# Attention times a gated low-rank MLP on one core: parts of q and k by way of a DRAM scratch, maxima on SyncE's queue, a new order

## The chip, the cores and the metric

One core of a Trainium2 chip. The metric is the device time of one execution of the kernel in microseconds (us); lower is better. All inputs and the output are float32 arrays in the chip's DRAM.

## What is computed

`x` is 4 x 256 x 512 (batches, tokens, features). Cut to what matters:

```python
xn = layernorm(x)
q, k, v = split(xn @ qkv_w + qkv_b, 3)         # 32 heads of 16
q, k = rope(q), rope(k)
scores = q @ k.T / 4 + causal_mask             # 256 x 256 for each batch and head
ctx = softmax(scores) @ v
s = ctx @ out_w + out_b
gates = softmax(top2(xn @ router_w.T))         # 4 experts
delta = sum_e gates_e * (xn @ A_e.T @ B_e.T) * 4
out = x + s * silu(delta)
```

## The kernel before

The work is cut into batches (4), tokens in halves of 128 (`t`), and heads in units of four. There are eight units to a batch, so 32 in all, and two neighbouring units are a pair.

**One order for all engines.** The string `TURNS` (L38) is a list of steps, written out by hand or by a planner. `plan` (L77) turns it into `ORDER`, numbering the steps of a kind. Each engine has a program of its own (`sp`, `pool`, `act`, `dve`, `pe`) that walks through `ORDER` and issues its own instructions for each step, with waits on semaphores. So `TURNS` sets for each engine the order of its instructions, and engines run ahead of each other as far as semaphores let them. SyncE's queue (`sp`) also works in order: a DMA that waits for a semaphore holds all DMAs behind it.

**The steps of a batch.**
- `ln_stats`, `ln_apply`, `xt`: statistics, normalisation, four TensorE transposes, and a split of the result into a rounded part `x_hi` (ScalarE, L469) and the rest `x_lo` (VectorE, L614).
- `weights` (six for q, k, v, A and router; two for `out_w`): ScalarE rounds a landed piece to `w_hi` (L462), VectorE or GpSimd (POOL) writes the rest to `w_lo` (L600, L405). The raw pieces lie in the memory of `stack`.
- `proj.b.t.c.j`: the product of batch `b`, half `t`, column group `c` (0 is q, 1 is k, 2 and 3 are v, the experts' A and the router), in four steps `j`: 0 and 1 are rounded times rounded (L802), 2 and 3 the two cross terms (L804, L805). q and k get the bias by one more matmul of `pick_rows` and `bias_rows` (L812). A q or k group is 13 matmuls of 512 columns, a v group 12 of 292 or 288.
- rope for q and k: two products on VectorE (L626, L628) and a sum on POOL (L410).
- `qkt`: four transposes of q or k (L818); ScalarE rounds the result to bf16 (L478) and VectorE takes the rest (L661).
- `mid`: the rest is split again into a second and a third bf16 part (ScalarE L486, POOL L419). `parts` then holds three parts of q and three of k for a batch; there is one such buffer.
- `stack.b.u`: SyncE copies the parts of unit `u` into `stack` with six DMAs, one for each pair of parts (0,0), (0,1), (0,2), (1,0), (1,1), (2,0) (L345). In `stack` the six pairs lie below each other in 96 partitions, so that one matmul over 96 partitions gives a score in nearly float32 precision. `stack` holds one batch; `stack.b.u` waits until `tt` has read unit `u` of the batch before.
- `row`, `seed`, `rmax`: scores with the query in the partition (L834), on a bank that ScalarE first fills with the causal mask (L515); VectorE takes the maximum of each row (L671). There are three such blocks to a unit, 96 in all.
- `msplit`, `mt`: the maxima of a pair are split into three bf16 parts on POOL, transposed (L844), copied by ScalarE to `m_rows` (L501) and brought by a DMA on ScalarE's own queue (L506) into partitions 96 to 98 of `stack`, against minus ones there.
- `tt`: transposed scores less the maxima (L861, 99 partitions), exponential on ScalarE (L526), causal mask on POOL (L439). There are again three to a unit.
- `pv`, `ov`: probabilities times v with a column of ones (L885), copied to `o_t` (L537). Then `otok`, `ctxt` (transposes, division by the sum), `wo` (the output product), `gate_a`, `gate_b`, `gmt`, `delta` (gates and experts), and the last multiplications; SyncE stores the result (L355, L352).

Three PSUM banks (`misc_bank`) are shared in turn by everything but `row`, `tt` and `pv`; `row` and `tt` have two banks each.

**Buffers and waits around the change.** The first split of the next batch writes `parts` anew, so ScalarE waits there until all eight units' DMAs of the batch before have landed (L474 to L477). At the start SyncE loads two halves of `x`, two weight pieces, then waits for VectorE's split of the bias, sends it by two DMAs into `bias_rows` (L319), loads `v_bias` and the rope table, and then the other four weight pieces (L314).

Of the kernel before, what the change touches and what calls it, by code (L numbers as in the profile page):

```python
# [43 lines left out]
experts proj.1.0.0.012 weights row*2 rmax*2 proj.1.0.1.3 proj.1.0.2.0 row rmax proj.1.0.2.1 seed proj.1.0.0.3
stack.0.6 proj.1.0.2.23 row rmax seed row rmax seed msplit row proj.1.1.1.0 rmax seed proj.1.1.1.1 gate_b
weights proj.1.1.1.2 mt row*2 rmax*2 proj.1.1.1.3 seed proj.1.1.0.01 row rmax seed proj.1.1.0.2 tt row*2 tt*2
rmax*2 seed msplit row rmax seed ln_apply proj.1.1.0.3 tt*3 row rmax mt row*2 rmax seed ln_apply rmax xt seed
proj.1.1.2.0123 row rmax tt*2 row rmax stack.0.7 msplit qkt*2 proj.1.1.3.0 mid*2 proj.1.1.3.123 qkt*2 pv seed
row rmax mid*2 gmt row rmax seed tt*2 xt proj.2.0.0.01 mt row rmax row ov tt*2 seed stack.1.0 rmax proj.2.0.0.23
proj.2.1.1.01 seed tt row rmax tt msplit proj.2.1.1.2 stack.1.1 tt*2 row*2 rmax seed stack.1.2 rmax seed  # L50
proj.2.1.1.3 mt row rmax pv ov ln_stats tt*2 row rmax row rmax seed*2 otok.0.0.0 otok.0.0.1 proj.2.1.0.01 tt row
rmax tt msplit proj.2.1.0.2 row*2 rmax*2 seed*2 proj.2.1.0.3 tt*2 row rmax mt ln_stats stack.1.3 proj.2.0.1.012
row*2 stack.1.4 pv rmax*2 ln_apply seed*2 tt*2 row rmax msplit delta*2 ov row tt row rmax*2 tt proj.2.0.1.3
# [23 lines left out]
def plan(NB, NU):  # L77
# [10 lines left out]
    for kind in ("msplit", "mt", "pv", "ov"):  # L88
        kinds[kind] = [(s,) for s in range(NB * NU // 2)]
# [16 lines left out]
def bass_attention_times_silu_lora(nc, x, w_all, bias, w_out, experts_b, rope, out):  # L106
# [34 lines left out]
    with ExitStack() as ctx:  # L141
# [823 lines left out]
```

## Time and profile before

| | |
|---|---|
| median of 2 runs | 231.25 us (230.23 to 232.28) |
| the profiled execution | 231.81 us |
| its span, first to last instruction | 230.0 us |
| TensorE (PE) busy | 205.7 us, 89% |
| VectorE (DVE) busy | 162.2 us, 71% |
| ScalarE (ACT) busy | 140.5 us, 61% |
| GpSimd (POOL) busy | 125.6 us, 55% |
| DMA | 22.30 MB, mean 97 GB/s |
| TensorE's granted clock | full throughout |

The profile is of one execution. PE is TensorE's matmuls, PEld its weight loads, SPq and ACTq the DMA queues of SyncE and ScalarE. Ends of matmuls are modelled: two that overlap are both counted as busy until their ends. Issues of DMAs don't count as busy time of an engine.

### The profile page before, as it was taken

To read this page: it belongs to the slowest core of one execution; us is meant where nothing else is said; L and a number is where in the kernel's file an instruction comes from. 1 tells how busy PE (TensorE), PEld (TensorE's weight loads), DVE (VectorE), ACT (ScalarE), POOL (GpSimd) and SP (SyncE) were. 2 spreads that over 40 slices of the span, in tenths; PEclk is the share of its full clock that TensorE was granted. 3 is DMA by queue.
4 is the path that set the end of the run, shared out by engine and by line. 5 is a ranking of instruction groups with operands and counts; after the bars stand their busy time and mean duration, and the time that the engine had idled before them with its cause. 6 is when DMAs were issued, how large, how long until landed. Compare 5 with 4: busy or idle time off the path is not lost.

```text
span 230.0 us, 5609 instructions
## 1 busy us (share of the span) xinstructions
PE 205.7 (89%) x1920; PEld 163.8 (71%) x1920; DVE 162.2 (71%) x364; ACT 140.5 (61%) x278; POOL 125.6 (55%) x237
## 2 busy tenths in 40 slices
PE   7679789989779999999899999589989979899993
PEld 7447688767667676779697878388877658677672
DVE  5666477898955687897748789567768659962552
ACT  2462532545859755686965686559677777867510
POOL 7209981467729564765645563718742635656401
PEclk9999999999999999999999999999999999999999
DMA  6899105555520455554034546530454555301102
GB/s 181 253 404 338 53 14 103 104 96 104 107 37 3 76 99 105 102 94 92 0 58 82 103 84 134 92 58 0 80 133 87 105 118 104 86 3 48 50 0 91
DMA packets 15818, 22.30 MB, mean 97 GB/s; under 512 B 5167, under 2 KB 5423, under 8 KB 15791
## 3 DMA queue, kind: packets, MB, share of 16 engines
q1 hardware_dynamic: 14686, 21.62, 41.7%
q10 hardware_dynamic: 1104, 0.34, 0.6%
q8 instruction: 16, 0.26, 0.5%
q14 instruction: 12, 0.09, 0.1%
HBM read 7.00 MB, written 2.10 MB: 40 GB/s over the span
## 4 chain that ended last, share of the span: by engine, by line
SPq 52%; PE 18%; DMA 9%; POOL 8%; ACT 5%; issue 5%; DVE 2%; DVEq 0%; ACTq 0%
SPq L345 49%; DMA stack<-parts 4%; POOL parts L419 3%; DMA stack<-in_w_all 3%; PE o_bank L885 3%; POOL w_lo L405 2%; POOL qk_rot L410 2%; PE t_bank L861 2%; ACT parts L478 2%; PE misc_bank L761 2%; PE misc_bank L763 2%; PE misc_bank L762 2%; ACT parts L486 2%; DMA o_t<-in_bias 1%; PE row_bank L834 1%
## 5 line engine op out<-in xcount | busy, mean ns | idle before, releaser
L671 DVE TENSOR_REDUCE mx<-row_bank 128x4 f32<-128x512 f32 x96 | 63.7, 686 | 16.7 <-PE row_bank L834 16.3
L439 POOL TENSOR_SCALAR_AFFINE_SELECT probs<-probs 128x256 f32<-128x256 f32 (+1 forms) x96 | 45.4, 485 | 41.0 <-ACT probs L526 39.2
L526 ACT ACTIVATE probs<-t_bank 128x512 f32<-128x512 f32 x96 | 52.9, 596 | 14.5 <-PE t_bank L861 14.2
L515 ACT ACTIVATE row_bank<-row_seed 128x512 f32<-128x512 bf16 x64 | 38.0, 602 | 21.7 <-DVE mx L671 20.6
L804 PE MATMUL misc_bank<-w_lo,x_hi 128*128 128x512 f32 (+2 forms) x128 | 44.1, 356 | 0.0
L805 PE MATMUL misc_bank<-w_hi,x_lo 128*128 128x512 f32 (+2 forms) x128 | 42.7, 345 | 0.0
L834 PE MATMUL row_bank<-stack 96*128 96x128 bf16 x384 | 33.8, 220 | 8.8 <-DMA stack<-parts 6.9
L834 PEld LDWEIGHTS row_bank<-stack 96*128 96x128 bf16 x384 | 24.2, 97 | 16.2 <-DMA stack<-parts 9.0
L802 PE MATMUL misc_bank<-w_hi,x_hi 128*128 128x512 f32 (+2 forms) x128 | 31.3, 363 | 3.8 <-ACT x_hi L469 1.8
L861 PE MATMUL t_bank<-stack 99*128 99x256 bf16 (+1 forms) x256 | 31.5, 247 | 0.7 <-ACT probs L526 0.6
L410 POOL TENSOR_TENSOR qk_rot<-qk_rot,rope_sin_part 128x512 f32<-128x512 f32 x16 | 20.4, 1279 | 13.3 <-DVE rope_sin_part L628 13.2
L804 PEld LDWEIGHTS misc_bank<-w_lo,x_hi 128*128 128x128 f32 x128 | 24.1, 188 | 3.0 <-DVE w_lo L600 0.7
L805 PEld LDWEIGHTS misc_bank<-w_hi,x_lo 128*128 128x128 f32 x128 | 24.1, 189 | 2.2
L802 PEld LDWEIGHTS misc_bank<-w_hi,x_hi 128*128 128x128 f32 x128 | 20.2, 189 | 7.5 <-ACT x_hi L469 1.8
L885 PE MATMUL o_bank<-probs,v_ones 128*17 128x128 f32 (+1 forms) x512 | 23.9, 327 | 0.0
L861 PEld LDWEIGHTS t_bank<-stack 99*128 99x128 bf16 x256 | 18.3, 98 | 7.7 <-issue 6.8
L419 POOL TENSOR_TENSOR parts<-part_rest,parts 128x512 bf16<-128x512 f32 x16 | 18.3, 1166 | 8.7 <-ACT parts L486 8.7
L885 PEld LDWEIGHTS o_bank<-probs,v_ones 128*17 128x17 f32 x512 | 13.2, 97 | 8.8 <-issue 1.2
L661 DVE TENSOR_TENSOR part_rest<-misc_bank,parts 128x512 f32<-128x512 f32 x16 | 10.7, 687 | 9.6 <-ACT parts L478 5.4
L478 ACT ACTIVATE parts<-misc_bank 128x512 bf16<-128x512 f32 x16 | 8.8, 597 | 11.5 <-PE misc_bank L818 6.6
L448 POOL TENSOR_TENSOR fin<-fin,xs 128x512 f32<-128x512 f32 x7 | 9.0, 1280 | 10.1 <-DVE fin L745 10.1
L626 DVE TENSOR_TENSOR qk_rot<-misc_bank,rope_t 128x512 f32<-128x512 f32 x16 | 11.0, 686 | 4.4 <-PE misc_bank L812 4.3
(109 smaller groups left out, 325.1 us busy)
## 6 DMA issues: line engine op xcount, KB each, us to landing
stack<-parts SPq DMA_DIRECT2D x192, 64.0 KB, 2.3
stack<-in_w_all SPq DMA_DIRECT2D x4, 512.0 KB, 6.4
out<-fin SPq DMA_DIRECT2D x7, 256.0 KB, 2.4
xs<-in_x SPq DMA_DIRECT2D x3, 512.0 KB, 10.4
stack<-in_w_all SPq DMA_DIRECT2D x2, 580.0 KB, 8.0
probs<-in_w_out SPq DMA_DIRECT2D x2, 512.0 KB, 10.1
xs<-in_x SPq DMA_DIRECT2D x2, 256.0 KB, 3.1
v_bias<-in_bias SPq DMA_DIRECT2D x1, 256.0 KB, 4.5
```

Source lines behind the costliest of these rows:

```text
L345: sp.dma_start(stack[D * slot:D * (slot + 1), :, 4 * u:4 * u + 4, :], parts[D * u:D * (u + 1), qp:4 + kp:3 + kp - qp, :, :]).then_inc(stac ...
L419: pool.tensor_tensor(pw[:, 2, :, :], rest, pw[:, 1, :, :], ALU.subtract).then_inc(parts_ready, 1)
L439: pool.affine_select(out=own, in_=own, compare_op=ALU.is_ge, fill=0.0, base=0, pattern=[[0, heads], [1, P]], channel_multiplier=-1).then_i ...
L515: nc.scalar.activation(row_bank[n % 2][:, :], row_seed[:, :], ACT.Copy).then_inc(row_seeded, 1)
L526: nc.scalar.activation(probs[:, n % NPR, :], t_bank[n % 2][:, :], ACT.Exp, scale=SCALE).then_inc(exp_done, 1)
L671: dve.tensor_reduce(m[:, o:o + 4, (2, 0, 1)[i]], row_bank[n_ % 2][:, :].rearrange("p (h n) -> p h n", h=4), AX.X, ALU.max).then_inc(row_ma ...
L802: pe.matmul(bank, x_hi[:, t, k, :], w_hi[:, k, c0:c1], start=(k == 0), stop=False)
L804: pe.matmul(bank, x_hi[:, t, k, :], w_lo[:, k, c0:c1], start=False, stop=False)
L805: last = pe.matmul(bank, x_lo[:, t, k, :], w_hi[:, k, c0:c1], start=False, stop=(k == KC - 1 and c >= 2))
L834: last = pe.matmul(row_bank[n % 2][:, h * P:(h + 1) * P], stack[0:96, 0, 4 * u + h, t * P:(t + 1) * P], stack[0:96, 1, 4 * u + h, kb * P:( ...
L861: last = pe.matmul(bank[:, j, :], stack[0:99, 1, 4 * u + h, kb * P:(kb + 1) * P], stack[0:99, 0, 4 * u + h, q0:S], start=(j == 0), stop=Tr ...
L885: last = pe.matmul(o_bank[32 * h:32 * h + D + 1, j * S + kb * P:(j + 1) * S], v_ones[:, b % 2, kb, 8 * h + 2 * g + j, :], probs[:, n % NPR ...
```

## The change

- For each batch there is a DRAM tensor `spill[b]`, laid out as (6 pair slots, 64, q or k, 2, 1024). New steps `spill.b.w.i` write part `i` of q (`w` = 0) or k (`w` = 1) to each slot that uses it: three DMAs for part 0, two for part 1, one for part 2, of 256 KB each.
- `stack.b.g` now fills a pair of units `g` (four to a batch) by one DMA of 96 x 8 KB from `spill[b]`. It waits for all twelve spills of its batch and for `tt` of the same pair in the batch before.
- So that a pair's rows are contiguous, the columns of q, k and their bias are permuted on the host (`by_unit`), and the rope products use a view with the unit innermost. `stack` is laid out by pair.
- ScalarE's first split of a batch now waits for the spills of the batch before to land, q and k apart.
- The rows of maxima go out in new steps `mrow` on SyncE's queue instead of ScalarE's.
- Bias rows: three small DMAs on ScalarE's queue bring the bias straight from DRAM into `bias_raw`; ScalarE rounds it, VectorE subtracts (now the rounded value less, with a `pick_rows` of -1 for it), in two `bias` steps. SyncE's queue no longer stops for it. The rope table moves to ScalarE's queue, `v_bias` to after the weights.
- The minus ones go out in four DMAs instead of two; some memsets move.
- `TURNS` is new as a whole.

The core of the diff:

```diff
 TURNS = """
-bias ln_stats*2 ln_apply weights ln_apply xt weights*2 proj.0.0.0.01 xt weights proj.0.0.0.2 weights
-proj.0.0.0.3 proj.0.0.1.0123 proj.0.1.0.0 weights proj.0.1.0.123 proj.0.1.1.0123 qkt*2 mid*2 qkt*2 mid
...
+ln_stats seed ln_stats weights*4 ln_apply weights ln_apply weights xt ln_stats xt proj.0.1.0.0 ln_stats ln_apply
+proj.0.0.1.012 bias*2 proj.0.0.0.01 proj.0.1.0.123 proj.0.0.0.23 proj.0.0.1.3 proj.0.1.1.0 ln_apply
+proj.0.1.1.123 qkt mid proj.0.0.3.0123 qkt*2 proj.0.0.2.0123 mid*2 qkt spill.0.0.0 spill.0.0.1 spill.0.1.0 xt
+mid spill.0.1.2 proj.0.1.3.0123 gate_a spill.0.0.2 ln_stats proj.0.1.2.0123 xt gate_b proj.1.0.1.01 ln_stats
+weights spill.0.1.1 stack.0.0 proj.1.0.1.23 proj.1.1.3.01 proj.1.0.0.0123 proj.1.1.3.23 proj.1.0.3.01 row rmax
...
-        stack = sb("stack", [P, 2, H, S], BF16)
+        stack = sb("stack", [P, NG, 2, 8, S], BF16)
...
+        PAIRS = ((0, 0), (0, 1), (0, 2), (1, 0), (1, 1), (2, 0))
+        spill = [nc.dram_tensor(f"spill{b}", (len(PAIRS), P // 2, 2, 2, 4 * S), BF16, kind="Internal").ap()
+                 for b in range(NB)]
...
-                if i == 1:
-                    sp.wait_ge(bias_split, 1)
-                    sp.wait_ge(bias_zeroed, 1)
-                    for row, part in enumerate((bias_hi, bias_lo)):
-                        sp.dma_start(bias_rows[row:row + 97:32, 0:E].rearrange("c (p j) -> c p j", j=BC).bitcast(F32),
-                                     part).then_inc(bias_rows_in, 16)
+                if i == NWQ - 1:
                     sp.dma_start(v_bias[:, :], bias[0:1, 2 * E:3 * E].broadcast_to([P, E])).then_inc(v_bias_in, 16)
-                    sp.dma_start(rope_t[:, :, :, :], rope.rearrange("(t p) a d -> p t a d", p=P)).then_inc(rope_in, 16)
...
+                if kind == "spill":
+
+                    _, b, w, i = step
+                    sp.wait_ge((qh_ready, mid_ready, parts_ready)[i], 4 * b + 3 + w)
+                    for slot, pair in enumerate(PAIRS):
+                        if pair[w] == i:
+                            sp.dma_start(spill[b][slot, :, w, :, :],
+                                         parts[:, 3 * w + i, :, :].rearrange("p g s -> p (g s)")).then_inc(spilled[w], 16)
                 if kind == "stack":
 
-                    _, b, u = step
-                    sp.wait_ge(parts_ready, 4 * (b + 1))
+                    _, b, g = step
+                    for w in range(2):
+                        sp.wait_ge(spilled[w], 96 * (b + 1))
                     if b:
 
-                        sp.wait_ge(t_full, 3 * (NU * (b - 1) + u + 1))
-                    for slot, (qp, kp) in enumerate(((0, 0), (0, 1), (0, 2), (1, 0), (1, 1), (2, 0))):
-                        sp.dma_start(stack[D * slot:D * (slot + 1), :, 4 * u:4 * u + 4, :],
-                                     parts[D * u:D * (u + 1), qp:4 + kp:3 + kp - qp, :, :]).then_inc(stack_in[u], 16)
+                        sp.wait_ge(t_full, 3 * (NU * (b - 1) + 2 * g + 2))
+                    kept = spill[b].rearrange("s (d g) a u n -> s d g (a u n)", g=NG)
+                    sp.dma_start(stack[0:96, g, :, :, :].rearrange("p a h s -> p (a h s)"),
+                                 kept[:, :, g, :]).then_inc(pair_in[g], 16)
+                if kind == "mrow":
+
+                    s = step[1]
+                    b, g = s // NG, s % NG
+                    wait_misc_read(sp, ("mt", s))
+                    if b:
+                        sp.wait_ge(t_full, 3 * (NU * (b - 1) + 2 * g + 2))
+                    sp.dma_start(stack[96:99, g, 0, :, :], m_rows[:, s % 2, :]).then_inc(m_in[s % 2], 16)
...
-            act.dma_start(bias_raw, bias.rearrange("o (p j) -> (o p) j", p=P)).then_inc(bias_in, 16)
+            act.wait_ge(bias_zeroed, 1)
+            for c, row in ((0, 0), (0, 1), (1, 1)):
+                act.dma_start(bias_raw[row:row + 97:32, c, :], bias.rearrange("o (r e) -> (o r) e", e=E)).then_inc(bias_in, 16)
+            act.dma_start(rope_t[:, :, :, :], rope.rearrange("(t p) a d -> p t a d", p=P)).then_inc(rope_in, 16)
...
                 if kind == "qkt":
                     _, b, t, w = step
                     wait_misc_full(act, step)
-                    if b and nth[step] % 4 == 0:
-
-                        for u in range(NU):
-                            act.wait_ge(stack_in[u], 96 * b)
+                    if b and t == 0:
+
+                        act.wait_ge(spilled[w], 96 * b)
...
                     nc.scalar.activation(m_rows[:, s % 2, :], misc(step)[0:48, 0:64].bitcast(BF16),
                                          ACT.Copy).then_inc(misc_freed(step), 1)
-                    wait_misc_read(act, step)
-                    if b:
-                        act.wait_ge(t_full, 3 * (NU * (b - 1) + 2 * g + 2))
-                    act.dma_start(stack[96:99, 0, 8 * g:8 * g + 8, :], m_rows[:, s % 2, :]).then_inc(m_in[s % 2], 16)
...
-                    pe.wait_ge(stack_in[u], 96 * (b + 1))
+                    pe.wait_ge(pair_in[u // 2], 16 * (b + 1))
```

The new order's places that the prediction counts: `stack.1.0`, `stack.2.0` and `stack.3.0` stand one step or a few before the first `row` of their batch, and the last `mid` of a batch stands 14.5, 17.6 and 8.3 us of TensorE work before it (counted in the list with the durations of TensorE's steps). Of the 16 `mrow` steps, 10 come directly behind a `stack` step in SyncE's list.

## Rows read from the trace of the kernel before

**Rows 1.** The page: span.

```profile
span 230.0 us, 5609 instructions
```

**Rows 2.** The page: the chain that ended last, shares by engine.

```profile
SPq 52%; PE 18%; DMA 9%; POOL 8%; ACT 5%; issue 5%; DVE 2%; DVEq 0%; ACTq 0%
```

**Rows 3.** The same chain in order of time: start us, us, what.

```profile
32.54 0.69 SPq L345
...
64.39 2.34 DMA stack<-parts
...
71.62 2.29 POOL parts L419 x2
74.55 1.41 SPq L345
```

**Rows 4.** Instructions by line, TensorE: busy us, mean ns | idle before, by releaser.

```profile
L834 PE MATMUL row_bank<-stack 96*128 96x128 bf16 x384 | 33.8, 220 | 8.8 <-DMA stack<-parts 6.9 <-DVE mx L671 1.7
L834 PEld LDWEIGHTS row_bank<-stack 96*128 96x128 bf16 x384 | 24.2, 97 | 16.2 <-DMA stack<-parts 9.0 <-issue 6.0
...
L818 PE MATMUL misc_bank<-ident,qk_rot 128*128 128x128 f32 x64 | 9.2, 277 | 4.6 <-DVE part_rest L661 3.1 <-POOL qk_rot L410 1.5
...
L818 PEld LDWEIGHTS misc_bank<-ident,qk_rot 128*128 128x128 f32 x64 | 7.0, 140 | 6.0 <-DVE part_rest L661 3.9 <-DVE rope_sin_part L628 1.1 <-issue 0.8
```

**Rows 5.** The chain in order of time, 111 to 125 us.

```profile
111.03 0.23 PE row_bank L834 x4
111.26 0.44 PE misc_bank L818 x4
...
112.25 0.13 PE misc_bank L804
...
113.33 1.43 PE o_bank L885 x32
...
119.11 0.23 PE misc_bank L804
...
125.23 0.24 PE t_bank L861 x4
```

**Rows 6.** Timeline: start us, us, engine line op, [idle before <-releaser].

```profile
7.87 1.06 ACT L462 ACTIVATE w_hi<-stack 128x1024 fp32r<-128x1024 f32 x1 [5.35 <-DMA stack<-in_w_all]
...
9.46 0.73 PE L802 MATMUL misc_bank<-w_hi,x_hi 128*128 128x512 f32 x2 [1.55 <-ACT x_hi L469]
...
17.45 1.18 ACT L462 ACTIVATE w_hi<-stack 128x1160 fp32r<-128x1160 f32 x1 [0.31 <-DMA stack<-in_w_all]
...
24.37 0.39 PE L812 MATMUL misc_bank<-bias_rows,pick_rows 128*128 128x512 f32 x1
...
38.61 0.40 PE L834 MATMUL row_bank<-stack 96*128 96x128 bf16 x4
...
202.70 0.61 PE L834 MATMUL row_bank<-stack 96*128 96x128 bf16 x8
...
225.88 0.39 PE L765 MATMUL misc_bank<-bias_rows,pick_rows 128*128 128x512 f32 x1
```

**Rows 7.** The page: DMA issues, count, KB each, median us from issue to landing.

```profile
stack<-parts SPq DMA_DIRECT2D x192, 64.0 KB, 2.3
...
out<-fin SPq DMA_DIRECT2D x7, 256.0 KB, 2.4
xs<-in_x SPq DMA_DIRECT2D x3, 512.0 KB, 10.4
```

**Rows 8.** Windows: busy us of each engine, PEclk, DMA share, GB/s.

```profile
10.00:20.00 10.00, 8.61 (x36) 5.78 (x36) 7.78 (x11) 5.20 (x6) 2.79 (x2) 1.00 1.04 389
```

**Rows 9.** One line: duration of ScalarE's DMA issues, ns min/median/max.

```profile
L506 ACTq DMA_DIRECT2D stack<-m_rows x16: 728/729/1487, 52.4 to 207.1; - x16
```

**Rows 10.** One line: duration of the rope's second product, ns min/median/max.

```profile
L628 DVE TENSOR_TENSOR rope_sin_part<-misc_bank,rope_t x16: 669/680/681, 17.7 to 145.0; 128x512 f32<-128x512 f32 x16
```

**Rows 11.** The page: ScalarE's DMA queue, packets, MB, share of 16 engines.

```profile
q10 hardware_dynamic: 1104, 0.34, 0.6%
```

More of the change, by code:

```diff
@@ L44 @@
[L44 to L53, printed above, removed]
@@ new lines @@
+rmax msplit weights stack.0.1 row rmax proj.1.1.0.3 row rmax gmt seed*2 proj.1.1.1.0 row rmax proj.1.1.1.12 row
+rmax row rmax seed proj.1.1.1.3 seed row stack.0.2 row rmax msplit rmax mt qkt*2 proj.1.0.2.0 seed
+proj.1.0.2.123 row rmax mid*2 row rmax mt qkt seed qkt mrow xt tt mid*2 stack.0.3 tt row rmax row rmax ln_stats
+seed proj.1.1.2.01 experts proj.1.1.2.2 seed proj.1.1.2.3 proj.2.0.0.012 tt mrow row xt row rmax msplit tt
+spill.1.0.0 tt rmax proj.2.0.0.3 tt*2 row proj.2.0.1.0 spill.1.0.1 spill.1.0.2 seed rmax seed proj.2.0.1.12 row
@@ new lines @@
+rmax tt proj.2.0.1.3 tt spill.1.1.1 row tt row mt rmax*2 qkt pv seed row seed ov spill.1.1.0 rmax spill.1.1.2
+stack.1.0 tt*2 row rmax msplit ln_stats qkt seed row rmax delta*2 mrow seed tt pv ov mt row tt rmax row rmax
+seed stack.1.1 proj.2.1.0.01 row otok.0.0.0 tt mrow rmax tt row proj.2.1.0.2 rmax msplit seed ctxt.0.0.0 tt*2
+row*2 rmax*2 seed*2 proj.2.1.0.3 tt*2 row rmax mid pv ov row*2 rmax*2 mid seed mt stack.1.2 seed proj.2.1.1.01
+mrow tt*2 row rmax proj.2.1.1.2 row tt row rmax seed msplit rmax tt stack.1.3 seed proj.2.1.1.3 row tt*2
@@ new lines @@
+proj.3.0.2.3 seed row tt rmax tt otok.1.1.0 row gmt tt row rmax*2 ctxt.0.1.1 seed*2 pv row rmax msplit mt
+spill.3.1.1 ctxt.0.1.0 tt*2 spill.3.1.2 stack.3.0 otok.1.0.1 row*2 rmax seed rmax otok.1.1.1 mrow tt wo.0.1.012
+seed row ov mt rmax tt row tt rmax stack.3.1 seed mrow wo.0.1.3 ctxt.1.0.0 row rmax tt*2 seed row rmax msplit pv
+ov row rmax row tt seed rmax seed proj.3.0.3.0123 mt mrow tt row tt rmax row rmax seed proj.3.1.3.012 gate_b
+proj.3.1.3.3 tt*2 row stack.3.2 row rmax*2 ctxt.1.0.1 tt seed pv ov msplit row rmax row rmax tt*2 seed*2 delta
@@ L74 @@
+ctxt.3.0.1 wo.3.0.123 ctxt.3.1.0 ctxt.3.1.1 delta wo.3.1.0123
 """
@@ L78, in plan @@
     kinds = {
-        "weights": [(0, i) for i in range(8)], "bias": [(0,)], "experts": [(0,)],
+        "weights": [(0, i) for i in range(8)], "bias": [(0,), (1,)], "experts": [(0,)],
     }
@@ L379, in _ @@
             for c, row in enumerate((0, 32, 96)):
[L380 removed]
+                link(pool.memset(pick_rows[row:row + 2, c, :].bitcast(F32), 1.0))
+                pool.memset(pick_rows[row:row + 1, c, :].bitcast(F32), -1.0).then_inc(picks_ready, 1)
                 pool.wait_ge(picks_ready, c + 1)
```

117 lines of the change are left out of this document (57 added, 60 removed).

## The prediction

> **What bounds the kernel now.** I read the page's head first, then the chain that ended last, then the lines with their idle time, and last the timeline at the places where the chain turns.
>
> TensorE is busy for 205.7 us (the table above) of a span of 230.0 [rows 1]. This is modelled time, in which matmuls overlap, so the share of 89% does not say how much is left to gain. The chain names another resource: 52% of it is SyncE's queue, nearly all on L345, where the stack is filled [rows 2]. In order of time the chain shows one cycle. From 32.54 us SyncE issues the 48 copies of batch 0; the last one lands at 66.7, so one issue takes (64.39 - 32.54) / 48 = 0.66 us. Only then may ScalarE overwrite `parts`; the splits of batch 1 end at 73.9, and SyncE starts again at 74.55 [rows 3]. That is a turn of 42 us for a batch, and there are three of them, between a head of 32.5 us and a tail.
>
> How much of the span is lost by this must be counted in TensorE's own work. Its pieces as the chain spaces them are: a `row` step 0.23 us, four fp32 transposes 0.44, a 292-column matmul 0.13, a `pv` step 1.43, a `tt` step 0.23, a 512-column matmul 0.23 [rows 5]. Times the counts in the order: 96 rows and 96 tt (44.2), 16 pv (22.9), 16 q or k products of 13 matmuls (47.8), 16 v products of 12 (25.5), 40 groups of four transposes (17.6), 32 wo steps (23.9), and 9 for what is left (ctxt, delta, gmt, mt). Together 191 us. The first product starts at 9.46, the last matmul ends at 226.3, and 3.7 us follow it [rows 6]. So 216.8 us hold 190.6 us of work and 26.2 us are lost. Split by the order's own list:
> - 9.46 to the first row at 38.61: 29.1 us for 23.1 of work, 6.0 lost.
> - to the last row, which ends at 203.1: 164.5 for 146.1, 18.4 lost.
> - to 226.3: 23.2 for 21.4, 1.8 lost.
>
> **The change part by part.**
>
> *The stack's transfers.* Per batch 48 copies of 64 KB go. In come 12 spills of 256 KB (a part of q or k is written 3, 2 and 1 times, to each pair slot that uses it), 4 loads of 96 x 8 KB = 786 KB, and 4 rows of maxima from ScalarE's queue: 20 issues for 48. At 0.66 us each this is 13 us for 32, in each cycle of 42. With `parts` free once the spills have landed, and a DRAM buffer for each batch, the refill no longer waits for the end of the loads: the cycle of rows 3 is broken. What is late next is TensorE itself and its hand-overs.
> How much of the middle's 18.4 us goes? TensorE's matmul rows show 6.9 us idle on the stack's copies and 3.1 us of transposes waiting behind the overwritten `parts`, 10.0 in all; its weight loads show 9.0 and 3.9, 12.9 in all [rows 4]. Below that lies nothing gained, if another wait takes each place; above it the whole 18.4. I take the middle of the two readings, 11.5. Left are 6.9 us, or 6.4 for the new middle, which holds 135.9 us of work instead of 146.1.
>
> *The round trip through DRAM.* An `out` store of 256 KB to DRAM lands in 2.4 us, a 64 KB copy within SBUF in 2.3 [rows 7], so a spill costs no more in latency. No load of 786 KB is shown. In the busiest stretch the queues moved 389 GB/s [rows 8]; a store carries 0.7 us of that, leaving 1.7 fixed, so a load takes 1.7 + 786/389 = 3.7 us. Bounds: 2.3 us (the small copy) and 10.4 (the 512 KB loads of `xs`, which stood behind the weights [rows 7]). I take 3.7, as little else is in the queue then. From the last split of a batch to its first row: 3 or 4 spills issued (2.6), landing 2.4, issue 0.6, load 3.7, together 9.3 us. It was 6 x 0.66 + 2.3 = 6.2.
> For batch 0, see the head. For batch 1 and 2 the new order has 14.5 and 17.6 us of TensorE work between the last `mid` step and the first row, against a need of 9.3 plus the split itself (POOL 1.15, ScalarE about 0.6): covered. For batch 3 it has 8.3 against 10.4, as only three spills are left: 2.1 us open.
>
> *The rows of maxima* leave ScalarE's queue, where each issue held ScalarE 0.73 us, 16 times, once 1.49 [rows 9]: 12.4 us of ScalarE, mostly beside other work. I count it at nothing beyond the wait times above (bounds 0 and -3), and SyncE's 16 issues are in the 20 above. [...]
>
> *The head.* Today SyncE stops after two weights for the bias rows and issues the other four behind them; ScalarE's last rounding of q/k/v weights starts at 17.45, on landing. But TensorE starts its products at 9.46, between the weights [rows 6]. The new order has ScalarE round all six weights before `xt`. All are issued by about 5 us. The first lands at 7.87, the second with it or up to 1 us later (both were issued first today too), and the other 2.23 MB at 389 GB/s 5.7 us after that: 14.2. Rounding takes 1.18, `x_hi` 0.6: products start at 16.0 (14.7 if the engines stream without a gap from 3 us on, 16.7 if the second weight is a full transfer later). So 6.5 us are given back at the start. In return the head is denser, with 30.0 us of work ahead of the first row, 0.9 of it before 16.0. TensorE reaches the first row at 16.0 + 29.1 = 45.1. The data path: four q/k products end at 28.1; from the last one to the start of the copies took 24.8 to 32.54 = 7.7 us today [rows 3, 6]; plus 9.3 is 45.1. Both are due together; for their friction I add 1.0 us. The first row comes 7.5 us later than now, with 6.5 us more of work done.
>
> *Bias rows, rope, POOL's start.* Three small ScalarE-queue DMAs, a 1024-element memset, one more rounding and subtraction of 0.6 to 0.7 us lie in the first 16 us, in which ScalarE and VectorE wait for weights: nothing, 0 to +1.4 us without that cover. The rope's product reads permuted columns with the same 512 elements as the 680 ns form today [rows 10], whose inner view is also broken up: same price (from -0.1 to +0.7 us each, were it twice as slow; 32 of them, a third on the path: up to 7.5).
>
> *The sum.* 16.0 + 29.1 + 1.0 + 135.9 + (6.4 + 2.1) + 25.1 of work after the last row + 1.8 lost there as now + 3.7 = 221.1 us of span. The profiled execution took 231.81 for its span of 230.0, so 1.8 lie around it: **222.9 us**, 3.8% under that execution and 3.6% under the median of 231.25, from which it is 0.56 away.
>
> **Rivals.**
>
> *A. No gain: the copies were never what held TensorE.* If the middle keeps its loss rate, 18.4 x 0.93 = 17.1 us, then 212.6 + 17.1 + 1.8 = 231.5 us (212.6 is the sum without the middle's loss). For it: 12.9 of 18.4 is put down to waits that appear when an order was made around them, and the tail of the chain between 110 and 125 us is pure TensorE. Against: a turn of 42 us is the sum of 32 of issues, 2.3 of landing and 7.9 of splits to within 0.2 us, with no room for anything else.
>
> *B. The waits vanish altogether.* With the start at 14.7, no friction in the head and 3 us lost in the middle: 212.6 - 1.3 - 1.0 + 3 + 1.8 = 215.1 us. For it: ScalarE's 12 us, and the stretch from 111.0 to 125.2 on the chain is TensorE's without a gap. Against: the two row banks and the three shared banks stay as they are, and so do the hand-overs through them.
>
> [...]
> [...]
>
> **How the numbers follow.** The forecast holds 0.50 (its own range 218 to 227), A 0.20, B 0.18, C 0.12. A measurement of this kernel tells about 2% from no change, that is 226.6 and 235.9 us. Faster: 0.45 of the forecast, all of B and 0.03 of A's lower side, 0.66. Same: the rest of the forecast and of A, 0.22. Slower: C, 0.12. The range goes from B to beyond A and leaves C out: 215 to 235.
>
> **What would show it.** Right: SyncE's queue issues about 80 DMAs and no longer leads the chain; TensorE's first product starts near 16 us and the first row near 46; a load lands in under 4.5 us; TensorE's idle time on the stack's DMA falls under 4 us, half of it in batch 3; the last row comes near 190. The head is wrong if the first row comes after 49. [...] A first row at 46 with a last row near 199 and no DMA waits would be A.

## The result and the profile after

The changed kernel takes 234.66 us (median of 11 runs), the kernel before 230.78 in the same comparison (10 runs); the ratio is 1.0201, with a 95% interval of 1.0153 to 1.0248. It is slower, by about 2%, with an interval clear of 1, and the forecast of 222.9 us is missed; the time lies just inside the range's upper end of 235. Here and below, medians are of all executions of a kernel, and ratios of those within 1.5% of its fastest.

The profiled execution took 237.44 us for a span of 235.7, 2.8 us over the median, at a mean granted clock of 0.949 against 1.000 before; the other executions of the same kernel were granted 0.943 to 0.963. What is said below of half clock is read with that in mind: its places are shown, its length differs between executions. Line numbers below are those of the changed kernel: L342 the spills, L353 the loads, L362 the rows of maxima, L856 `row`, L883 `tt`, L824/826/827 the products, L840 the fp32 transposes.

The page of the kernel after: span, TensorE and its granted clock in 40 slices of 5.9 us, the chain by engine.

```profile
span 235.7 us, 5472 instructions
...
PE   7318999987999988999999999999599899999983
...
PEclk9955999997999997999999999999799999999999
...
PE 65%; DMA 14%; ACT 6%; DVE 5%; SPq 5%; POOL 2%; issue 1%; DVEq 0%; ACTq 0%; POOLq 0%
```

Against [rows 2] SyncE's queue has fallen from 52% of the chain to 5%, and TensorE leads it. What the change was to remove is gone. But in slices 2 and 3 TensorE is nearly idle, and slices 3 and 4 show half clock (5 of 10); three later slices, 10, 16 and 29, show lower clocks again.

The timeline of the head: TensorE, then ScalarE, VectorE and GpSimd, each by itself.

```profile
16.41 2.33 PE L807 MATMUL misc_bank<-ident,xn 128*128 128x128 f32 x8 [8.22 <-DVE xn L631]
19.43 0.79 PE L824 MATMUL misc_bank<-w_hi,x_hi 128*128 128x512 f32 x1 [0.69 <-ACT x_hi L497]
```

```profile
8.27 1.28 ACT L537 ACT_TABLE_LOAD   x1 [8.27 <-PE row_bank L794]
...
10.10 6.00 ACT L490 ACTIVATE w_hi<-stack 128x1024 fp32r<-128x1024 f32 x6
```

```profile
11.18 4.63 DVE L622 TENSOR_TENSOR w_lo<-stack,w_hi 128x1024 fp32r<-128x1024 f32 x4 [6.00 <-ACT w_hi L490]
15.72 0.54 DVE L631 TENSOR_SCALAR xn<-xs,ln_mv,ln_rs 128x512 f32<-128x512 f32 x1
17.03 0.55 DVE L631 TENSOR_SCALAR xn<-xs,ln_mv,ln_rs 128x512 f32<-128x512 f32 x1 [0.76 <-POOL ln_rs L414]
```

```profile
16.42 0.57 POOL L414 TENSOR_TENSOR ln_rs<-ln_ve,neg_half 128x1 f32<-128x1 f32 x1 [10.08 <-DVE xn L631]
```

This is a chain through four engines. The `seed` step is second in the new order, so ScalarE loads its table and seeds a row bank behind TensorE's opening, and rounds the first weight at 10.10, where [rows 6] have 7.87. VectorE's four `w_lo` stand in the queue ahead of `xn`: the first waits 6.00 us for its rounding, and the four then take 4.63; GpSimd's second `ln_rs` waits for the first `xn`; TensorE's transposes of x wait for `xn` and start at 16.41 after 8.22 us of idleness; the products come at 19.43, against 9.46 before.

The chain in order of time, from the last product for q and k to the first row.

```profile
33.86 0.24 PE misc_bank L834
...
37.79 0.61 SPq L342
...
44.32 0.60 SPq L342
44.96 3.52 DMA spill<-parts
48.55 5.73 DMA stack<-spill
54.32 0.62 PE row_bank L856 x8
```

All twelve spills of the batch are issued in a row, one every 0.65 us (11 of them make the 7.2 us up to 44.96), the last lands in 3.52, the load in 5.73: 16.5 us from the first spill to the first row. The pace is about that of the issues: the 64 KB copies of the kernel before left one every 0.66 us too [rows 3], and a spill's issue takes 0.52 to 0.63 us even with nothing else under way (p1 below). But 12 x 262 KB in 7.8 us is also 403 GB/s, and the busiest windows of 2 us move hardly more (405 GB/s from 12 to 14 us in the kernel before, 406 from 10 to 12 in the changed one, 408 there in e4), so the transfers are hardly faster. GpSimd's timeline has the last split of the batch:

```profile
41.76 1.17 POOL L440 TENSOR_TENSOR parts<-part_rest,parts 128x512 bf16<-128x512 f32 x1 [0.71 <-ACT parts L513]
```

It ends at 42.93, and four of the twelve spills are issued behind it, the first at 43.02.

Windows of TensorE's clock: us, busy (instructions) of PE, PEld, DVE, ACT, POOL, granted clock, DMA share, GB/s.

```profile
16.40:24.30 7.90, 7.07 (x20) 5.23 (x21) 3.48 (x8) 1.71 (x3) 7.74 (x9) 0.50 0.83 261
...
88.00:92.00 4.00, 2.76 (x15) 2.51 (x16) 2.20 (x5) 1.45 (x4) 2.26 (x8) 0.69 0.78 196
...
166.00:171.00 5.00, 2.71 (x18) 2.55 (x19) 2.32 (x6) 1.18 (x3) 1.18 (x5) 0.70 0.20 55
```

The timeline of TensorE's rows that waited, and the groups of instructions by line that answer to [rows 4].

```profile
54.32 0.62 PE L856 MATMUL row_bank<-stack 96*128 96x128 bf16 x8 [2.42 <-DMA stack<-spill]
...
89.24 0.42 PE L856 MATMUL row_bank<-stack 96*128 96x128 bf16 x4 [1.97 <-DMA stack<-spill]
...
168.29 1.03 PE L856 MATMUL row_bank<-stack 96*128 96x128 bf16 x8 [2.59 <-DMA stack<-spill]
```

```profile
L856 PE MATMUL row_bank<-stack 96*128 96x128 bf16 x384 | 35.2, 226 | 8.4 <-DMA stack<-spill 8.1 <-ACT row_bank L537 0.2
L883 PE MATMUL t_bank<-stack 99*128 99x256 bf16 (+1 forms) x256 | 32.7, 249 | 0.0
```

The first rows of batches 0, 1 and 3 find no stack (2.42, 1.97 and 2.59 us; with 1.13 us for a later load of batch 3, 8.1 in all), and with each goes a stretch of lower clock (0.50 granted from 56 to 58, from 90 to 92 and from 168 to 171 us): eight row matmuls take 1.03 us at 168.29 and 0.62 at 54.32. No `tt` waits at all. The page's DMA issues, which answer to [rows 7]:

```profile
spill<-parts SPq DMA_DIRECT2D x48, 256.0 KB, 2.9
stack<-spill SPq DMA_DIRECT2D x16, 768.0 KB, 5.4
```

**Where the 14.6 us between 221.1 and 235.7 of span are.** First row 54.3 for 46.1: 8.2 us. From there to the end of the last row at 204.7 it takes 150.4 us for 144.4 (135.9 of work and 8.5 lost): 6.0 us. From there to the end 31.0 us for 30.6 (25.1 + 1.8 + 3.7): 0.4 us.

### The profile page after: what moved, and what is told of

It reads as the page before. It is cut to its first block, busy times and chain, and to the rows that moved or that the text cites. A ratio compares the mean times of both kernels' runs of the same rounds, so it can differ in the third digit from the quotient of the medians.

```text
span 235.7 us, 5472 instructions
## 1 busy us (share of the span) xinstructions
PE 211.7 (90%) x1920; PEld 171.8 (73%) x1920; DVE 163.1 (69%) x363; ACT 140.9 (60%) x279; POOL 126.1 (54%) x240
## 4 chain that ended last, share of the span: by engine, by line
PE 65%; DMA 14%; ACT 6%; DVE 5%; SPq 5%; POOL 2%; issue 1%; DVEq 0%; ACTq 0%; POOLq 0%
DMA stack<-spill 9%; PE row_bank L856 8%; PE o_bank L907 8%; PE t_bank L883 7%; PE misc_bank L824 7%; PE misc_bank L826 6%; PE misc_bank L827 6%; DMA spill<-parts 5%; SPq L342 4%; PE misc_bank L783 3%; PE misc_bank L784 3%; PE misc_bank L785 3%; PE row_bank L794 3%; PE misc_bank L916 3%; DVE w_lo L622 2%; PE misc_bank L840 2%
## 5 line engine op out<-in xcount | busy, mean ns | idle before, releaser
L693 DVE TENSOR_REDUCE mx<-row_bank 128x4 f32<-128x512 f32 x96 | 62.9, 685 | 20.3 <-PE row_bank L856 20.0
L548 ACT ACTIVATE probs<-t_bank 128x512 f32<-128x512 f32 x96 | 53.7, 597 | 11.3 <-PE t_bank L883 10.9
L826 PE MATMUL misc_bank<-w_lo,x_hi 128*128 128x512 f32 (+2 forms) x128 | 44.4, 358 | 0.0
L827 PE MATMUL misc_bank<-w_hi,x_lo 128*128 128x512 f32 (+2 forms) x128 | 43.6, 351 | 0.0
L856 PE MATMUL row_bank<-stack 96*128 96x128 bf16 x384 | 35.2, 226 | 8.4 <-DMA stack<-spill 8.1
L856 PEld LDWEIGHTS row_bank<-stack 96*128 96x128 bf16 x384 | 25.4, 100 | 16.8 <-DMA stack<-spill 9.0
L824 PE MATMUL misc_bank<-w_hi,x_hi 128*128 128x512 f32 (+2 forms) x128 | 32.6, 379 | 1.1 <-ACT x_hi L497 0.7
L883 PE MATMUL t_bank<-stack 99*128 99x256 bf16 (+1 forms) x256 | 32.7, 249 | 0.0
L824 PEld LDWEIGHTS misc_bank<-w_hi,x_hi 128*128 128x128 f32 x128 | 21.8, 202 | 3.7 <-ACT x_hi L497 1.1
L883 PEld LDWEIGHTS t_bank<-stack 99*128 99x128 bf16 x256 | 19.0, 99 | 5.1 <-issue 4.0
L807 PE MATMUL misc_bank<-ident,xn 128*128 128x128 f32 x32 | 5.6, 313 | 8.4 <-DVE xn L631 8.2
```

Source lines behind the costliest of these rows:

```text
L548: nc.scalar.activation(probs[:, n % NPR, :], t_bank[n % 2][:, :], ACT.Exp, scale=SCALE).then_inc(exp_done, 1)
L693: dve.tensor_reduce(m[:, o:o + 4, (2, 0, 1)[i]], row_bank[n_ % 2][:, :].rearrange("p (h n) -> p h n", h=4), AX.X, ALU.max).then_inc(row_ma ...
L824: pe.matmul(bank, x_hi[:, t, k, :], w_hi[:, k, c0:c1], start=(k == 0), stop=False)
L826: pe.matmul(bank, x_hi[:, t, k, :], w_lo[:, k, c0:c1], start=False, stop=False)
L827: last = pe.matmul(bank, x_lo[:, t, k, :], w_hi[:, k, c0:c1], start=False, stop=(k == KC - 1 and c >= 2))
L856: last = pe.matmul(row_bank[n % 2][:, h * P:(h + 1) * P], stack[0:96, u // 2, 0, 4 * (u % 2) + h, t * P:(t + 1) * P], stack[0:96, u // 2, ...
```

## The experiments

Theory H: the new order of the head, and the round trip of batch 0 through DRAM behind it, give back what the middle gains. Rivals: the load is slowed by its pitch in DRAM, or runs on only six of the 16 DMA engines, as many as its view has slots, an assumption of the author's (L); the half clock is the loss (W); SyncE's queue, now with the maxima, is the loss (Q); the open reloads of batches 1 and 3 are (R). Rival C of the prediction, the slower kernel, is the six engines of L and the maxima of Q together. All ratios are to the kernel before, measured on the same chip.

**p1_loads: the transfers by themselves.** One execution; one transfer at a time on SyncE's queue, each waited for; the whole computation is left out.

```
t[0:96, 0:4096] <- the load's own view            # 6 slots x 16 x 8 KB, twice
t[0:96, 0:4096] <- 96 rows of 8 KB end to end
t[:, 0:3072]    <- the same bytes to 128 partitions
t[:, 0:4096]    <- 1 MB to 128 partitions
t[0:96, 0:4096] <- z[0:96, 0:4096]                # within SBUF
```

> A kernel that computes nothing: it stores and loads zeros, each DMA after the last has landed. First the spills' stores (256 KB, 128 rows of 2 KB), then the load of a pair (768 KB, 96 partitions of 8 KB) in the layout of the changed kernel and from DRAM rows that lie end to end, then the same bytes to 128 partitions, in pieces of 4 and 2 KB, 64 partitions, 1 MB, and within SBUF. If the load of 5.4 us is slow for its pitch in DRAM (32 KB between the rows of neighbouring partitions, 512 KB between slots), the end-to-end load lands in 3.7 to 4.2 us. If it is the 96 partitions or the 8 KB pieces, the end-to-end load takes 5.4 us too, and 128 partitions or smaller pieces take under 4.5. If it runs on six engines, its rate is 6/16 of the best one, and the DMA share in its window stays under 0.4. If 5.4 us is just what 768 KB cost, all take about the same.

The timeline of SyncE's queue (start us, us the issue takes); since each waits for the last, the distance of two starts is the time of one.

```profile
54.31 0.33 SPq L46 DMA_DIRECT2D t<-spill  x1
59.36 0.31 SPq L47 DMA_DIRECT2D t<-spill  x1
64.36 0.30 SPq L48 DMA_DIRECT2D t<-flat  x1
69.28 0.34 SPq L49 DMA_DIRECT2D t<-flat  x1
73.55 0.32 SPq L50 DMA_DIRECT2D t<-spill  x1
...
98.35 0.35 SPq L55 DMA_DIRECT2D t<-flat  x1
103.10 0.61 SPq L56 DMA_DIRECT2D t<-z  x1
108.24 0.33 SPq L57 DMA_DIRECT2D t<-spill  x1
```

The window of the first load: its length, clock, the mean busy share of the 16 DMA engines, GB/s.

```profile
54.31:59.36 5.05, 0.00 (x0) 0.00 (x0) 1.00 0.60 156
```

The load of the change takes 5.0 us (L46, L47), the same bytes end to end 4.9 (L48), to 128 partitions 4.3 (L49), within SBUF 5.1 (L56). Asked for in smaller pieces (L50 to L52) it takes 5.2 to 5.3, and to partitions 32 to 127 (L57) 5.3. So neither the pitch (5.0 for 4.9) nor DRAM (5.0 for 5.1) costs anything here. Nor did the load run on six engines: they would be 6/16 or 0.38 of the 16 at most, and the share is 0.60. L is wrong. 1 MB to 128 partitions takes 4.8 us (L55), less than 786 KB to 96. So this size and form took 5.0 with nobody else about, where the forecast had 3.7.

**e2_head: x transposed between the first weights.** One line of the order differs; it also moves the first `seed` behind the fourth weight.

```
-ln_stats seed ln_stats weights*4 ln_apply weights ln_apply weights xt ln_stats xt proj.0.1.0.0 ...
+ln_stats*2 ln_apply*2 weights xt weights xt weights*2 seed weights*2 ln_stats proj.0.1.0.0 ...
```

> The changed kernel with the first steps in another order: both normalisations and transposes come between the first weights, as in the kernel before, and the first seed after the fourth weight. Theory head: products start near 9 us in place of 19.4, the clock does not fall, the first row comes 5 to 9 us earlier, and the run is 5 to 8 us shorter than the changed kernel (227 to 230 us). Theory middle: the new order loses as much later whatever the start, and the run is shortened by under 3 us.

231.24 us, ratio 0.9955 (0.9892 to 1.0017). The products start at 10.4 us and the first row at 49.0 in place of 54.3. By the ratios (1.0201 less 0.9955, of 230.8) the order of the head alone is worth 5.7 us, as much as the whole loss and 1 us more; the executions spread from 227.6 to 235.5 us, and by the medians alone it is 3.4. In order of time the round trip of batch 0 is as long as in the changed kernel: first spill 32.38, first row 49.0, 16.6 us.

The profiled execution of the change overstates its head somewhat. e3 below has the same head, and its products start earlier:

```profile
17.95 2.93 PE L821 MATMUL misc_bank<-w_hi,x_hi 128*128 128x512 f32 x6 [0.69 <-ACT x_hi L489]
```

Its first row stands at 51.8. TensorE's 32 opening transposes took 5.13 us there and 6.62 in the changed kernel's execution, and the seed, the roundings and x wait behind them. So 2.8 to 5.3 us of the first row's delay are the order's. What the seed's place and x's place are worth apart is not separated here; b1 has x's alone.

**b1_head: the kernel before with x behind the weights, as in the change.** Its moves stay within SBUF, and its first `seed` stays where it was.

```
-bias ln_stats*2 ln_apply weights ln_apply xt weights*2 proj.0.0.0.01 xt weights proj.0.0.0.2 weights ...
+bias ln_stats*2 weights*4 ln_apply weights ln_apply weights xt*2 proj.0.0.0.0123 ...
```

> The kernel before, with one thing changed: the order of its head, in which the first five weights stand ahead of both transposes of x, as in the changed kernel, and nothing of its moves through SBUF. Theory 'the head of the change costs by itself': its first product starts at 17 to 19.5 us in place of 9.5, a stretch at half clock follows it, and the time is 5 to 8 us over the kernel before's, at 1.02 to 1.035 of it. Rival 'before, SyncE's moves set the end, and the head has slack': the first product is as late, but the time is within 2 us of before. The answer tells how much of what the moves through DRAM gave the head took back.

(Five weights stand ahead of the last `ln_apply`, and all six ahead of both `xt`.)

240.98 us, ratio 1.0413 (1.0357 to 1.0469): 9.6 us slower, more than either theory said. TensorE's timeline shows the same picture as in the changed kernel: the transposes wait for `xn`.

```profile
16.59 1.08 PE L785 MATMUL misc_bank<-ident,xn 128*128 128x128 f32 x4 [9.93 <-DVE xn L609]
19.43 1.11 PE L785 MATMUL misc_bank<-ident,xn 128*128 128x128 f32 x4 [1.75 <-DVE xn L609]
20.19 1.20 PE L802 MATMUL misc_bank<-w_hi,x_hi 128*128 128x512 f32 x2
```

Its first row stands at 48.4 for 38.6, 9.8 us later: this kernel has no slack in its head, and about all of the delay arrives at the end. Read the other way round, the changed kernel is 4.9 us faster than a kernel with such a head and the old moves (1.0413 less 1.0201).

**e1_warm: 56 transposes in the idle stretch of the head.** They work on a bank that nobody reads.

```
+for n in range(56):
+    pe.transpose(misc_bank[2][:, (n % 4) * P:(n % 4 + 1) * P], ident[:, :], ident[:, :])
```

> The changed kernel with 56 transposes of the identity into a bank that is free, between TensorE's opening and its first real work, so that it has no idle stretch from 8.2 to 16.4 us. Theory clock: the granted clock stays at full from 8 to 24 us, the products start at 19 us as before but end 3 to 4 us sooner, and the run is 3 to 4 us shorter than the changed kernel (231 us, level with before). Theory data path: the first row waits for spills whatever TensorE does, and the run is shortened by under 1 us.

234.18 us (5 executions), ratio 1.0161 (1.0094 to 1.0228), which overlaps that of the change. The windows:

```profile
8.20:16.40 8.20, 6.06 (x54) 5.61 (x52) 5.12 (x6) 7.23 (x8) 0.64 (x2) 1.00 1.05 380
16.40:19.00 2.60, 1.34 (x5) 0.95 (x6) 2.23 (x5) 1.48 (x3) 2.54 (x4) 0.51 1.08 378
19.00:24.30 5.30, 5.30 (x15) 4.16 (x16) 1.99 (x5) 0.24 (x1) 5.13 (x6) 0.60 0.62 203
```

The fill keeps 1.00 for 8 us, but it ends 2.12 us before the first transposes of x, and as x is transposed, the clock falls all the same (0.51 from 16.4 to 19.0 us). First row 53.9 for 54.3. This doesn't test W in the head: the fill did not do what it was made for, and what the half clock costs there apart from the order stays open. By the ratios the filled stretch alone saves 0.9 us, which is within the error.

**e4_fill: 18 transposes ahead of rows 0, 24 and 72**, where batches 0, 1 and 3 wait for their load.

```
+if n in (0, 24, 72):
+    if n: pe.wait_ge(row_max, n)
+    for j in range(18): pe.transpose(row_bank[(n + 1) % 2][...], ident[:, :], ident[:, :])
```

> The changed kernel with 18 transposes of the identity (about 2 us at full clock) ahead of the first rows of batches 0, 1 and 3, where TensorE waits for the reload of the stack. They go into the row bank that is next overwritten. Theory clock: each of the three drops to half clock (3.2 us long, 1.6 us lost) goes, and the run is 3 to 5 us shorter. If the drop costs nothing because other engines are behind anyway, the change is under 1 us; if the filler itself delays the rows, the run is longer by up to 2 us.

233.14 us, ratio 1.0130 (1.0091 to 1.0169). The page's clock shows that all stretches but that of the head are gone.

```profile
PEclk9955999999999999999999999999999999999999
```

Against the change this is 1.6 us by the ratios, less than the 3 to 5 expected, with intervals that just overlap. **e5_head_fill**, e2's head with the same fill, took 230.24 us, ratio 0.9954 (0.9917 to 0.9991): no better than e2 without the fill, though its page shows lower clocks in the head alone.

> The two edits together: the head's order of e2_head and the three fillers of e4_fill. If the head's late start and the half clock after each open reload are two separate costs, the gains add: 0.9955 - 0.007 to 0.010 against the kernel before, 227 to 229 us. If both came out of the same slack, the ratio stays at 0.995.

So W is a part, some 0 to 2 us at these places, and not the loss. That clock and time go together is seen elsewhere, without showing which leads: the six executions of e7 (below), one and the same kernel, took 225.89 and 226.31 us at a mean granted clock of 0.992, 228.93 at 0.968, 230.67 and 231.45 at 0.970, and 232.81 at 0.961.

**e3_actq: the rows of maxima on ScalarE's queue again**, the rest as changed.

```
-    wait_misc_read(sp, ("mt", s))
-    sp.dma_start(stack[96:99, g, 0, :, :], m_rows[:, s % 2, :]).then_inc(m_in[s % 2], 16)
+    act.dma_start(stack[96:99, g, 0, :, :], m_rows[:, s % 2, :]).then_inc(m_in[s % 2], 16)
```

> The changed kernel with the rows of maxima issued by ScalarE again, right behind its copy, as in the kernel before. In the changed kernel's trace no `tt` waits for a DMA, so the rival C of the prediction (maxima held behind the loads) gives no gain here: under 1 us either way. ScalarE spends 16 x 0.73 = 12 us more on issues: if these lie on the path, the run is 2 to 5 us longer.

238.28 us, ratio 1.0257 (1.0188 to 1.0326): not faster, rather slower, though the interval overlaps the change's. By line its `tt` steps wait where the change's do not.

```profile
L880 PE MATMUL t_bank<-stack 99*128 99x256 bf16 (+1 forms) x256 | 32.9, 246 | 3.2 <-DMA stack<-m_rows 1.8 <-ACT probs L545 1.2
```

Q is wrong, and so is what rival C of the prediction has of the maxima: no `tt` waits for them on SyncE's queue (0.0 us at L883 in the changed kernel), and on ScalarE's they wait 1.8 us.

**e6_direct: e2, with the first pair of batch 0 copied within SBUF** (12 copies of 64 KB ahead of the last four spills), so that the first rows don't wait for the round trip.

```
+if step == ("spill", 0, 1, 2):
+    for u in range(2):
+        for slot, (qp, kp) in enumerate(PAIRS):
+            sp.dma_start(stack[D * slot:D * (slot + 1), 0, :, 4 * u:4 * u + 4, :], parts[u::8, ...])
```

> e2_head with the first pair of batch 0 brought into the stack straight from `parts`, by 12 copies of 64 KB as in the kernel before, behind 8 of the 12 spills; all else as in e2_head, with the first load left out. Theory round trip: what holds TensorE from 46.5 to 49.0 us is the way through DRAM (12 spills, 3.6 us to land, 5.8 us of load), so the first row comes at 44 to 46.5 us, the idle stretch and the half clock after it go, and the run is 3 to 5 us shorter than e2_head. Theory issue: SyncE has 11 more issues of 0.66 us, which delay the other three loads by 7 us; then row 6 (57.8 us in e2_head) waits instead, and the gain is under 1 us.

235.74 us, ratio 1.0178 (1.0139 to 1.0217), 5 us worse than e2. SyncE's queue in the timeline:

```profile
38.57 7.65 SPq L342 DMA_DIRECT2D stack<-parts  x12
46.26 3.80 SPq L350 DMA_DIRECT2D spill<-parts  x4
52.03 0.82 SPq L363 DMA_DIRECT2D stack<-spill  x2
```

The first row comes at 47.3 for 49.0, but the other loads start at 52.03 for 43.20, and TensorE waits for the first of them:

```profile
57.64 0.61 PE L871 MATMUL row_bank<-stack 96*128 96x128 bf16 x4 [5.03 <-DMA stack<-spill]
```

The rows' idle time on DMA grows from e2's 8.1 to 10.7 us. Twelve more issues cost 7.65 us of queue: what is saved on the way of the first pair is lost on the next.

**e7_head2: e2's idea carried on, with the products in the order in which the weights land**, biases early, the statistics of batch 1 later.

```
+... weights xt weights xt bias proj.0.0.0.01 proj.0.1.0.01 weights bias weights proj.0.0.0.2
+proj.0.1.0.2 proj.0.0.0.3 weights proj.0.1.0.3 seed weights proj.0.0.1.0123 proj.0.1.1.0123 qkt mid ...
```

> The changed kernel with a head more like that of the kernel before: also the products in the order in which the weights land (both q halves on the first two weights, then k), the bias steps early, and batch 1's normalisation behind the products. Against e2_head this takes away TensorE's idle stretches between 8 and 14 us and at 20.5 us and the half clock from 12 to 19 us, together some 5 us. Theory head: the first row comes 3 to 5 us earlier than 49.0 and the run is 2 to 4 us shorter than e2_head. If the split of the last q and k parts or the 3.1 MB of spills sets the first row by itself, it comes less than 1.5 us earlier.

229.80 us, ratio 0.9779 (0.9699 to 0.9858), first row at 48.9. GpSimd's timeline shows what holds it now.

```profile
17.73 2.71 POOL L426 TENSOR_TENSOR w_lo<-stack,w_hi 128x1160 fp32r<-128x1160 f32 x1
20.41 1.28 POOL L431 TENSOR_TENSOR qk_rot<-qk_rot,rope_sin_part 128x512 f32<-128x512 f32 x1
21.66 2.70 POOL L426 TENSOR_TENSOR w_lo<-stack,w_hi 128x1160 fp32r<-128x1160 f32 x1
```

**e8_head3** takes the two subtractions (`w_lo`) to VectorE (and the statistics of batch 1 between k's products); **e9_mid3** also places batch 3's last `mid` directly behind its `qkt`, 6.7 us of TensorE's work earlier; **e10_mid3_fill** adds the 18 transposes at rows 0 and 24.

```
 e8   -if kind == "weights" and step[2] >= 4:        (GpSimd)   +if kind == "weights" and step[2] >= 6:
 e8   -if kind == "weights" and step[2] < 4:         (VectorE)  +if kind == "weights" and step[2] < 6:
 e9   -... row qkt spill.3.1.0 seed wo.0.0.23 row tt ... row mid rmax
      +... row qkt mid spill.3.1.0 seed wo.0.0.23 row tt ... row rmax
```

> The changed kernel with e7's head, and GpSimd relieved: the low parts of the last two weights are formed by VectorE (in e7 GpSimd took 2.7 us for each, between its rope sums), and the normalisation of batch 1 stands among k's products. Theory 'GpSimd sets the head of e7': no row of TensorE waits 3 to 5 us for the rope sums before the first spill, so the first row comes 2 to 4 us before e7's 48.9, and the time is 1.5 to 4 us below e7's on the same chip, at 0.96 to 0.975 of the kernel before. Rival 'the transfers set it' (twelve spills at 400 GB/s and a load of 5.7 us, wherever the sums end): the first row stays within 1 us of e7's, and the time within 1 us of it. Rival 'VectorE is as full': the first row comes later, and the time is over e7's.

> e8 with one step more moved: batch 3's last rope and split of k and q (mid) stands right behind its product with the positions, some 6.7 us of TensorE work earlier in the order, so that its last spills, and the load behind them, leave earlier. Theory 'open reloads': the wait of a row of batch 3 for its load (2.6 us at 168 us in the changed kernel), and the half clock of some 3 us behind it, go; 2 to 4 us below e8. Rival 'the time is given back in the tail' (rows of batch 3 end sooner, and the tail of 30.6 us grows by as much): under 1 us below e8, with the last row earlier by 2 us or more. Rival 'SyncE or the buffers set the load, not mid': the wait stays over 1.5 us, and the time is e8's.

> e9 with 18 transposes of the identity, whose results nobody reads, ahead of row 0 and of row 24 (some 2.9 us of TensorE work at full clock each, in which it would stand idle for the load). Theory 'the half clock after an open reload costs about half of its length': the granted clock after both loads stays at 1.00, and the time is 1.5 to 3 us below e9's. Rival 'the slack behind takes it up, as in e5' (e5 with the fill was within its interval of e2 without): within 1 us of e9. Rival 'the fill is late': the rows start later than in e9 by the rest of the fill, and the time is 0 to 2 us over e9.

| kernel | median us | ratio (95%) | first spill, first row |
|---|---|---|---|
| e8 | 224.94 | 0.9729 (0.9689 to 0.9769) | 28.34, 45.0 |
| e9 | 222.53 | 0.9621 (0.9583 to 0.9658) | 27.58, 43.8 |
| e10 | 224.24 | 0.9694 (0.9649 to 0.9740) | 27.58, 44.4 |

e8's first row comes 3.9 us before e7's, as the theory on GpSimd said; its ratio is 0.5% lower with overlapping intervals, and executions of equal clock (0.992), on different chips, stand at 223.8 to 225.8 for 225.9 and 226.3, so at most 2 us of the 3.9 are seen at the end, and they are within the error. For e9 against e8, the timelines of TensorE with the first rows of batch 3 (and for e9 also of batch 0), first e8, then e9:

```profile
157.96 1.03 PE L856 MATMUL row_bank<-stack 96*128 96x128 bf16 x8 [3.00 <-DMA stack<-spill]
```

```profile
43.81 0.62 PE L856 MATMUL row_bank<-stack 96*128 96x128 bf16 x8 [2.12 <-DMA stack<-spill]
...
153.92 0.62 PE L856 MATMUL row_bank<-stack 96*128 96x128 bf16 x8 [0.56 <-DMA stack<-spill]
```

Of the wait of 3.00 us 0.56 are left, and the slow rows behind it are gone (0.62 us for 1.03): 2.5 us by the ratios. R holds for batch 3; for batch 1 it was not tried. e10's fill only costs (1.7 us by the ratios); the profiled execution of e9 shows a whole clock without it:

```profile
PEclk9999999999999999999999999999999999999999
```

e9 beats both kernels: 8.8 us under the kernel before, 13.4 under the changed one by the ratios.

## Why the prediction was wrong

**The mechanism in the middle was right.** The cycle of [rows 3] is broken, SyncE no longer leads, and the `tt` steps wait for nothing. With a sound head and batch 3's `mid` moved, the same moves through DRAM give 222.53 us, where 222.9 was forecast for the change as it was. That these two numbers meet is chance: e9's first row comes 2.3 us before the forecast one, and its rows still wait 5.3 us for loads.

**The start of the products (16.0 forecast, 19.43 measured).** The step that failed is "Rounding takes 1.18, `x_hi` 0.6: products start at 16.0". The landing of the weights was right: the last piece is issued at 5.1 us, and pieces of its size land 8.8 us after their issue in the median, which makes 13.9 for 14.2. ScalarE starts late, behind the seed, rounds all six without a wait and ends at 16.1, against 15.4. But the sum followed ScalarE alone and took x as ready. In the order written out, `xn` stands behind four `w_lo` on VectorE and the second `ln_rs` behind the first `xn` on GpSimd, so that normalisation, eight transposes and `x_hi` come after the weights and not beside them. Of the 3.4 us, 1.5 are this execution's (17.95 in e3).

The prediction also put the half clock at nothing: from 16.4 to 24.3 us 0.50 was granted. On the chain six product matmuls take 2.93 us at 19.43, and four take 0.93 at 31.07. TensorE waits for nothing from the first product to the last for q and k, and yet they take 14.7 us for 12.1; the clock is what is left to explain it. So the last one ends at 34.1 for 28.1. b1 and e2 show what such a head is worth: 9.6 us in the kernel before and, by the ratios, 5.7 in the changed one.

**From the last product to the first row (17.0 forecast, 20.2 measured).** The forecast had 7.7 us to the end of the last split and 9.3 from there. It takes 8.8 (34.1 to 42.93) and 11.4 (to 54.32). "3 or 4 spills issued (2.6)" held: four are left, and the last is issued 2.0 us behind the split. Landing took 3.5 for 2.4, behind eleven others, and the load 5.7, its issue included, for 0.6 and 3.7; p1 shows 5.0 of it to be the load's own. So the first row's 8.2 us are 6.0 of products, 1.1 of the way to the last split and 2.1 of the round trip, less the 1.0 that was added for friction. Seen from TensorE, 2.42 of the 8.2 are a wait for the load; most of the rest is the late start and the half clock.

What the sum did not see is a second bound that here falls due at the same moment. A spill carries one part of q or of k for the whole batch, so the first may go only when the third of the four `qkt` steps has been rounded (ScalarE at 37.8, SyncE at 37.79), and the twelve fill the queue from there: the ninth, which needs the last split, leaves at 43.02 either way. The 16.2 to 16.7 us from first spill to first row come back in e2, e8 and e9, whatever stands ahead of them; in e7, whose last splits come late, they are 21.1.

**The middle (8.5 lost forecast, 14.5 measured).** "Covered" failed for batch 1 by the same terms: its last split ends at 76.86, seven spills are left instead of three or four, the last lands in 2.83, the load in 5.54, and the row stands at 89.24, 12.4 us later for 9.3; 1.97 us stand open. For batch 3, 2.1 us were forecast open and 2.59 measured; its last spill landed in 4.67 us, its load in 5.21. What was not in the sum is the lower clock that goes with such waits here (0.50 from 90 to 92 and from 168 to 171 us); e4 puts 1.6 us on it, within its error. Idle time on the stack's loads was to fall under 4 us and is 8.1.

**The tail** was right to 0.4 us. **Rival C** named the right sign by the wrong mechanism. That the load would run on a few DMA engines was the author's assumption, and no run shows it: p1 has a busy share of 0.60 where six would give 0.38 at most. No `tt` waited for its maxima, and putting them back on ScalarE's queue gains nothing (e3, ratio 1.0257 for 1.0201). So its chance of 0.12 rested on an estimate alone. **The chances** erred with it: the head had one sum and no rival, and a first row "after 49" stood only among the signs of error. That the time lies inside the range is luck: the range reached to 235 for the scatter of rival A and left a slower kernel out. By e2 (0.9955) and e7 (0.9779), which change nothing but the order of the head, that order decided whether the change gains or loses.

Not settled: how much of the middle's 6.0 us in the profiled execution is its clock, as that execution is 2.8 us over the median; and what the half clock of the head costs by itself.

## What to carry to other kernels

When an order written out by hand changes, follow the first product through every engine's queue in the new order, step by step: a step that is cheap and early in the dataflow (here the normalisation of x) is late once it stands behind steps that wait for transfers. The round trip through DRAM (16.2 to 21.1 us from the first spill of batch 0 to its first row in these runs) had two bounds, and counted wherever nothing covered it: what was left to do behind the last step that it needed, and what its twelve issues cost in a row (7.8 us in the changed kernel) from the step at which the first of them might go. Measure a transfer of the size and form that is added, or bound it by the largest row shown, before a forecast rests on it.

## What the runs showed of the hardware

- One load of 8 KB to each of 96 partitions takes 4.9 to 5.1 us by itself, from DRAM in two layouts or from SBUF (p1, one execution); 8 KB to each of 128 partitions takes 4.8, and 6 KB to each of 128 takes 4.3. More bytes over more partitions were not slower. Why is not shown.
- TensorE idle for 1.97 us before 89.24 in the changed kernel goes with a granted clock of 0.69 from 88 to 92 us; idle for 2.12 us before 43.81 in e9, it is granted 1.00 from 40 to 48. What tells the two apart is not shown.
- In e1 TensorE was granted 1.00 up to 16.4 us, with 2.12 us of idleness before 15.75, and 0.51 in the next 2.6 us, in which it was busy for 1.34.
- TensorE's 32 opening transposes take 6.62 us in the changed kernel's profiled execution and 5.13 in e3's, at a granted clock of 1.00 in the rows of both. Why is not shown.
